# Spreading keys and queries to two head positions on ScalarE instead of GpSimd, in a chunked scan

### What does this kernel compute?

```python
def step(S, inp):
    qi, ki, vi, ei = inp
    kh = jnp.einsum('bchd,bhde->bche', ki, S)
    target = vi - ki
    mu = jnp.mean(kh, -1, keepdims=True)
    rstd = jax.lax.rsqrt(jnp.var(kh, -1, keepdims=True) + EPS)
    kh_hat = (kh - mu) * rstd
    g = w * kh_hat + b - target
    gw = g * w
    v_new = (gw - jnp.mean(gw, -1, keepdims=True) - kh_hat * jnp.mean(gw * kh_hat, -1, keepdims=True)) * rstd
    A = jnp.einsum('bchd,bshd->bhcs', qi, ki)
    A = jnp.where(tri, A, 0.0) * jnp.transpose(ei, (0, 2, 1))[:, :, None, :]
    qh = jnp.einsum('bchd,bhde->bche', qi, S) - jnp.einsum('bhcs,bshe->bche', A, v_new)
    o = qi + _ln(qh, w, b)
    S = S - jnp.einsum('bchd,bche->bhde', ki * ei[..., None], v_new)
    return (S, o)
```

### What does the change do?

ScalarE writes the spread keys and queries, each in two copies (one for each place of two) with a scale taken for each partition from `own_head`. Keys of two chunks ahead follow the copy of the state; queries of two chunks ahead (before: one) come at the end of ScalarE's turn, when TensorE has read the old ones. GpSimd is left with the mask alone, which waits only for its products and for its buffer. The semaphores of keys and queries now count two for each chunk.

```diff
--- before.py
+++ after.py
@@ -1164,20 +1164,6 @@
 
         @block.gpsimd
         def _(pool):
-            pairs = lambda t: t.rearrange("p (f h c) -> p f h c", f=2, h=2)
-            mask = lambda m: m[:].rearrange("p (h c) -> p h c", h=2).unsqueeze(1).broadcast_to([P, 2, 2, C])
-            wide = lambda t: t.unsqueeze(2).broadcast_to([P, 2, 2, C])
-
-            two_heads = lambda t: t.rearrange("p f (h c) -> p f h c", h=2)
-
-            def spread_k(i, u):
-                pool.tensor_tensor(two_heads(k_bd(u)), wide(chunk(kt, i)), mask(S["own_head"]),
-                                   ALU.mult).then_inc(k_ready, 1)
-
-            def spread_q(i, u):
-                pool.tensor_tensor(two_heads(q_bd(u)), wide(chunk(qt, i)), mask(S["own_head"]),
-                                   ALU.mult).then_inc(q_ready, 1)
-
             def cut(i, u):
 
                 pool.wait_ge(products_ready, i + 1)
@@ -1187,35 +1173,40 @@
                                    S["causal"][:].unsqueeze(1).broadcast_to([P, 2, B]),
                                    ALU.mult).then_inc(kq_ready, 1)
 
-            def body(m, u):
-
-                pool.wait_ge(qs_ps, m)
-                pool.wait_ge(k_back_ready, m * 2 + 2)
-                spread_k(m + 2, u)
-                spread_q(m + 1, 1 - u)
-                cut(m, u)
-
-            spread_k(0, 0)
-            spread_k(1, 1)
-            spread_q(0, 0)
-            pool.wait_ge(prep_ps, 1)
-            pool.wait_ge(k_back_ready, 2)
-            spread_k(2, 0)
-            spread_q(1, 1)
             cut(0, 0)
-            body(1, 1)
-            with pool.Fori(1, NC // 2 - 1) as n:
-                body(n * 2, 0)
-                body(n * 2 + 1, 1)
-            pool.wait_ge(qs_ps, NC - 2)
-            spread_q(NC - 1, 1)
-            cut(NC - 2, 0)
-            cut(NC - 1, 1)
+            cut(1, 1)
+            with pool.Fori(1, NC // 2) as n:
+                cut(n * 2, 0)
+                cut(n * 2 + 1, 1)
 
         @block.scalar
         def _(act):
             act.wait_ge(a_in, 32)
             act.activation(one_a[:, :, 0, :], one_a[:, :, 1, :], ACT.Square).then_inc(setup, 1)
+
+            two_heads = lambda t: t.rearrange("p f (h c) -> p f h c", h=2)
+
+            def spread_k(i, u):
+                for h in range(2):
+                    act.activation(two_heads(k_bd(u))[:, :, h, :], chunk(kt, i), ACT.Copy,
+                                   scale=S["own_head"][:, h * C:h * C + 1]).then_inc(k_ready, 1)
+
+            def spread_q(i, u):
+                for h in range(2):
+                    act.activation(two_heads(q_bd(u))[:, :, h, :], chunk(qt, i), ACT.Copy,
+                                   scale=S["own_head"][:, h * C:h * C + 1]).then_inc(q_ready, 1)
+
+            def next_k(i, u):
+
+                act.wait_ge(k_back_ready, i * 2 + 2)
+                if later(i) or i:
+                    act.wait_ge(qs_ps, i)
+                spread_k(i + 2, u)
+
+            def next_q(i, u):
+
+                act.wait_ge(qs_ps, i + 1)
+                spread_q(i + 2, u)
 
             def prepared(i, u):
 
@@ -1238,14 +1229,25 @@
             def body(i, u, more=True):
                 act.wait_ge(s_ps, i)
                 act.copy(state, ps_s[:, 0:2 * DK]).then_inc(state_ready, 1)
+                if later(i) or i < NC - 2:
+                    next_k(i, u)
                 root(i)
                 output(i - 1, 1 - u)
                 if more:
                     prepared(i + 1, 1 - u)
-
+                if later(i) or i < NC - 2:
+                    next_q(i, u)
+
+            spread_k(0, 0)
+            spread_k(1, 1)
+            spread_q(0, 0)
+            spread_q(1, 1)
             prepared(0, 0)
+            act.wait_ge(prep_ps, 1)
+            next_k(0, 0)
             root(0)
             prepared(1, 1)
+            next_q(0, 0)
             body(1, 1)
             with act.Fori(1, NC // 2 - 1) as n:
                 body(n * 2, 0)
@@ -1270,7 +1272,7 @@
 
             def prepare(i, u, next_k=True):
 
-                k_at, q_at, read = at(i + 2), at(i + 1), at(i - 1)
+                k_at, q_at, read = at(i * 2 + 4), at(i * 2 + 2), at(i - 1)
                 pe.wait_ge(zeroed, 1)
                 if next_k:
                     pe.wait_ge(k_ready, k_at)
@@ -1316,7 +1318,7 @@
 
             pe.wait_ge(zeroed, 1)
             pe.matmul(ps_s[:, 0:2 * DK], S["ident"][:], V["zero"], start=True, stop=False, skip_group_check=True)
-            pe.wait_ge(k_ready, 1)
+            pe.wait_ge(k_ready, 2)
             pe.wait_ge(state_ready, 1)
             blocks(halves(ps_kh[0][:, 0:2 * DK]), k_bd(0), halves(state), True, True).then_inc(kh_ps, 1)
             prepare(0, 0)
@@ -1355,7 +1357,7 @@
 
             def turn_k(i, u):
 
-                dve.wait_ge(k_ready, i + 1)
+                dve.wait_ge(k_ready, i * 2 + 2)
                 if later(i) or i >= 2:
                     dve.wait_ge(s_ps, i - 1)
                 for f in range(2):
```

### What does the profiler show before the change?

How to read it: one execution, slowest core, us unless ns; L and a number is a source line. 1 busy time by engine, 2 the same in 40 slices (tenths; PEclk the granted TensorE clock), 3 DMA queues, 4 the chain that set the end, 5 groups by cost and what they waited for, 6 DMA issues and landing times. The chain is left out here.

```text
span 840.8 us, 25713 instructions
## 1 busy us (share of the span) xinstructions
PE 618.6 (74%) x8376; PEld 468.6 (56%) x8377; DVE 444.6 (53%) x1935; ACT 227.7 (27%) x830; POOL 386.9 (46%) x549
## 2 busy tenths in 40 slices
PE   4886999999943982246666666614888999999970
PEld 4664777777732541245555555513756777777750
DVE  4651233222218339279999999987573222222326
ACT  1421333333311541012222222213331333333320
POOL 4265777777520006122222222263056777777730
PEclk8897999999985995555555555555799999999995
DMA  7994222233116111621010000120101322223207
GB/s 261 366 354 124 87 86 92 83 90 66 20 55 235 50 64 35 64 55 25 25 25 25 9 20 21 26 51 0 51 1 29 101 81 84 91 87 85 41 1 249
DMA packets 55431, 69.69 MB, mean 83 GB/s; under 512 B 26294, under 2 KB 47510, under 8 KB 54304
## 3 DMA queue, kind: packets, MB, share of 16 engines
q1 hardware_dynamic: 39216, 37.55, 14.9%
q0 software_dynamic: 12096, 24.95, 10.8%
q10 hardware_dynamic: 4080, 6.69, 2.3%
HBM read 52.35 MB, written 24.90 MB: 92 GB/s over the span
## 5 line engine op out<-in xcount | busy, mean ns | idle before, releaser
L704 PE MATMUL bank<-w_gu,work 128*128 x504 | 188.1, 496 | 2.7 <-ACT work L666 2.5
L1266 PE MATMUL bank<-work 32*32 32x16 f32 x6112 | 120.8, 227 | 83.9 <-issue 30.5
L1266 PEld LDWEIGHTS bank<-work 32*32 32x32 f32 x6112 | 110.5, 152 | 94.1 <-issue 94.1
L626 POOL DMA_INDIRECT res_d<-work,put x126 | 127.2, 1009 | 59.4 <-DVE work L656 39.3
L620 POOL DMA_INDIRECT work<-xln_d,take x126 | 122.5, 972 | 45.4 <-issue 34.8
L649 DVE TENSOR_TENSOR work<-work,bank 128x192 f32<-128x192 f32 x126 | 44.7, 355 | 175.3 <-ACT work L675 175.3
L704 PEld LDWEIGHTS bank<-w_gu,work 128*128 128x128 f32 x504 | 95.0, 193 | 48.0 <-issue 9.4
L675 ACT ACTIVATE work<-bank 128x192 f32<-128x192 f32 x126 | 41.6, 330 | 221.0 <-PE bank L704 221.0
L656 DVE COPY work<-bank 128x256 f32<-128x256 f32 x126 | 53.5, 425 | 75.3 <-PE bank L726 75.3
L1174 POOL TENSOR_TENSOR work<-work,own_head 128x64 f32<-128x64 f32 x64 | 20.6, 323 | 155.1 <-DVE work L1362 141.8
L724 PE MATMUL bank<-w_d,work 128*128 x252 | 75.7, 382 | 0.7 <-DVE work L656 0.7
(11 more groups left out here) (213 smaller groups left out, 964.6 us busy)
## 6 DMA issues: line engine op xcount, KB each, us to landing
w_gu<-w_gu_in SPq DMA_DIRECT2D x3, 3456.0 KB, 25.0
work<-res_d SPq DMA_DIRECT2D x16, 512.0 KB, 6.3
w_d<-w_d_in SPq DMA_DIRECT2D x3, 1152.0 KB, 29.0
xln_d<-work SPq DMA_DIRECT2D x16, 128.0 KB, 1.8
work<-xln_d,take POOLq DMA_INDIRECT x126
res_d<-work,put POOLq DMA_INDIRECT x126, 2.4
w_gu<-w_gu_in ACTq DMA_DIRECT2D x1, 1920.0 KB, 11.7
w_d<-w_d_in SPq DMA_DIRECT2D x3, 576.0 KB, 31.6
```

What stands on the lines that cost most here:

```text
L626: pool.indirect_dma_start(S["res_d"], bass.IndirectOffsetOnAxis(ap=S["put"][:, s:s + 1], axis=0), y[:, s % RING, :], None, bounds_check=la ...
L704: mm = pe.matmul(ps_gu[u % 2][:, 0:2 * I], xt[:, u % 2, f * P:(f + 1) * P], S["w_gu"][:, bass.ds(e, 1), f * 2 * I:(f + 1) * 2 * I], start= ...
L1266: mm = pe.matmul(out[q, f], lhs[q, f], rhs[q, f], start=start and f == 0, stop=stop and f == 1, skip_group_check=True, tile_position=(b, b))
```

### How fast was the old version?

| what | value |
|---|---|
| median of 3 runs | 838.4 us (837.12 to 841.63) |
| profiled execution | 842.6 us, span 840.8 us |
| engines busy over the span | PE 618.6, DVE 444.6, POOL 386.9, ACT 227.7 us |
| busy from 450 to 500 us, in the scan | PE 31.11, DVE 46.18, ACT 11.99, POOL 14.32 of 50 us; PEclk 0.50 |
| one chunk: GpSimd's L1174, L1178, L1186 start | 502.90, 503.18, 503.46 us, 0.32 us each |
| one chunk: ScalarE's L1240, L1236, L1231, L1226 start | 503.21, 504.18, 504.29, 504.45 us, lasting 0.18, 0.20, 0.18, 0.27 us |
| one chunk: TensorE's second group (`prepare`, `with_state`) | 503.75 to 504.80 us, idle 0.38 us before it, until GpSimd's L1178 |
| one chunk: VectorE's last operation for v, L1410 | 505.24 to 505.43 us |
| the same VectorE operation L1405 | 0.22 us at 504.73 |
| VectorE L1381 in all 64 chunks | shortest 177, median 314, longest 355 ns |

### Did it help?

Faster: a run takes 1.2% less time than it did.

The kernel takes 829.82 us (median of 4 runs, 828.01 to 831.51) beside 838.25 us before (4 runs, 837.12 to 841.63): 8.4 us less. The measured ratio is 0.9884 with a 95% interval of 0.9855 to 0.9912; it is not the quotient of the two medians (0.990) and makes 9.7 us less (7.4 to 12.2). The direction was right and the time lies in the range, but the step is 1.7 times the one forecast by the medians and twice by the ratio.

The account below looks back on a forecast made before the run. The prediction took the scan's serial VectorE-TensorE-VectorE loop, 64 chunks of about 3.0 us, as the bound. With 0.28 us a pair given back, a net 0.17 us times 31 pairs made some 5 us: 833.4 us, range 828.5 to 838.5.

Parts of the forecast that it names:

- What would be won: VectorE's L1376 to L1384, without spreads and mask beside them: 0.37 us a pair back, perhaps 0.1 more after the branch.
- The net of 0.17 us a pair: Scan loop: the gain left after the part given back, 0.17 us a pair, times 31 pairs, some 5 us.
- What would be given back: Mask beside VectorE's forming of v: up to 0.17 us a chunk, taken as 0.28 us a pair.
- ScalarE and TensorE can carry it: Four copies of 0.18 to 0.20 us fit ScalarE's gaps; keys perhaps 0.1 us later, within TensorE's 0.6 us slack.
- The way to slower: Copies of 0.4 us or more, late keys, TensorE ending after v: 0.15 us a chunk, about 847 us; slower: chance 0.09.

Follow-up runs that it names:

- the run made for this question: Kernel after plus, per chunk on GpSimd, a 128x1 product and two 128x64 memsets at the spreads' old place: 827.28 us, ratio 0.979, a pair 5.63 us.

### Why the forecast had the right sign and too small a step

**Main cause of the measured gain.** The scan is a serial loop through VectorE, which squares kh, the product of keys and state (x*x), multiplies it once more, and goes on to v, which the next chunk's kh needs. Both products read two operands from SBUF, and of GpSimd's three 128x64 operations a chunk the second spread had stood in the way of x*x (in one chunk of two) and the causal mask in the way of the product behind it (in both). With them gone from that place a pair of chunks takes 5.63 us instead of 6.04, and the product behind x*x takes 184 ns in all 64 chunks instead of 314 in the median. That this is contention and not an earlier or cheaper spread is shown by putting two products that nobody reads and the mask back on GpSimd, with ScalarE still spreading: 5.93 us, 0.30 of the 0.40 us back. The mask alone, put back there, gave 5.80 us. With only the mask taken from that place and all the spreads left on GpSimd, a pair took 5.83 us: half of the gain needs no work on ScalarE.

**What would be won.** The forecast compared chunks with GpSimd busy and idle and took 0.37 us a pair, perhaps 0.1 more behind the loop's branch. It was 0.40: 0.36 in the products and 0.03 behind the branch. This step held. The net of 0.17 us a pair that the forecast goes by does not follow from 0.37 less the 0.28 given back, which is 0.09; it needs 0.08 of the perhaps 0.1.

**What would be given back: the step that failed.** The forecast expected the mask to start as soon as its products were copied, beside VectorE's last steps for v, and charged 0.28 us a pair for it. In the loop the charge was zero: VectorE's three last products for v kept their 0.22, 0.23 and 0.19 us. The term went wrong in two ways.
- The place. The mask began 0.09 us after VectorE had started its last product for v in one chunk and 0.24 us after it in the other, and lay beside two transposes, which kept their 0.30 us. The forecast left ScalarE's and TensorE's times as they had been, but a scaled copy takes 306 ns (not 180 to 200), the pair of key copies 0.53 us, and TensorE's next group started 0.45 and 0.34 us later in the two chunks of a pair (the forecast had perhaps 0.1), so products and mask came later too. The Trainium skill (ScalarE: Activation LUTs, What ACT_TABLE_LOAD costs) gives 186 ns + 0.833 ns an element for an activation and 93 ns more for each per-partition operand; for 32 elements and one such operand that is an estimate of 306 ns, and the trace agrees. With it the delay could have been seen.
- The price. The forecast took one collision of 0.17 us near the scan's end, where the mask had begun 0.01 us ahead of VectorE's product, as the rate for nearly every chunk. The same trace had a cheaper one 2.6 us earlier: a spread 0.09 us ahead, and a product of 0.31 us instead of 0.22.

```profile
541.15 0.32 POOL L1178 TENSOR_TENSOR work<-work,own_head 128x64 f32<-128x64 f32 x1 [1.12 <-PE bank L1266]
541.24 0.31 DVE L1407 TENSOR_TENSOR work<-work 128x64 f32<-128x64 f32 x1
```

The runs show that VectorE pays only when GpSimd's operation has begun before its own, and less the longer before. With the mask held back to x*x it began 0.01 us ahead in one chunk of two (x*x 0.36 us instead of 0.19) and 0.03 us too late for the product behind x*x in the other, which cost nothing: 5.80 us a pair. A product started 0.04 us after one of VectorE's last products for v cost nothing at all, 5.63 us a pair. Where the mask truly ran beside v, with the spreads still on GpSimd, it was 0.09 us ahead in one chunk of two, and cost 0.08 us a pair.

**The sum.** 31 pairs at 0.40 us would be 12.4 us; the scan in the two traces is 11.2 us shorter, and the timed difference is 8.4 us by the medians and 9.7 us by the ratio, with an interval from 7.4 to 12.2 us (838.25 us times 0.0088 and 0.0145). The stages outside the scan, which the change does not touch, move by nearly 4 us between two executions. Why they do was not tried, and it shows in the times: four kernels whose pair takes the same 5.63 us have ratios to before from 0.979 to 0.988. The forecast of 5.0 us lies below the interval because of the term given back alone; without it the same sum reads 11.5 us (31 times 0.37), or 14.0 us with the 0.08 us that it had added. That the time still fell into the forecast's range owes something to luck: the timed step came out smaller than the 11.2 us that the scan lost in the traces.

**ScalarE and TensorE can carry it.** The forecast held that four more copies fit on ScalarE and that TensorE had 0.6 us of slack. Right, but by less than was said. ScalarE is busy 31.33 of 50 us instead of 11.99, four copies a chunk at 306 to 323 ns instead of 0.18 to 0.20 us. TensorE's group ended 0.64 to 0.67 us ahead of v before, and now 0.11 us ahead in one chunk of a pair and 0.03 us in the other. In that other chunk TensorE already began on the next kh 0.08 us later than in the first (0.37 us after VectorE's last product for v had started, not 0.29); the loop did not feel it, since VectorE had its branch and two small operations to do before it could use kh. The way to slower, late keys that make TensorE end after v, was put at copies of 0.4 us or more, and was missed by one tenth of a microsecond.

**The rule behind it.** The Trainium skill (SBUF — State Buffer, Who interferes with whom) says that a VectorE instruction with two SBUF inputs contends with a GpSimd instruction that reads SBUF, and that the order of issue decides which of them waits. The traces agree on both: products with one operand from PSUM kept 0.18 and 0.22 us beside GpSimd's products, products with two from SBUF did not, and the one that came second was the longer. The same page (SBUF — State Buffer, SBUF: two separate sides) of the Trainium skill also says that the one that starts first keeps the shared ports for its whole instruction and that the other blocks. In the records here the loss is smaller: GpSimd's operation is shown with 0.32 us, and VectorE's beginning with it took only 0.17 us more. In the eight traces 262 products of VectorE (x*x, the one behind it and the three last for v) begin within 0.165 us behind a 128x64 operation of GpSimd that reads SBUF. All but one fit an estimate made from them, to within 0.03 us: the product loses about 0.18 us less the time by which GpSimd's operation began first (0.01 us ahead: 0.17 lost; 0.04: 0.13; 0.09: 0.08 to 0.09; 0.14: 0.03; 0.18 and more: nothing), as if such an operation stood in the way for the first 0.18 us of its record. Other sizes were not tried. By the section Who interferes with whom of the Trainium skill a GpSimd operation that only writes does not contend with such a product. Beside the mask that was held back by memsets, a memset began some 0.05 us ahead of x*x 33 times and x*x kept its 0.19 us, which agrees; the run made for this question did not tell the two apart, since there neither products nor memsets began close enough ahead.

### What carries over to other kernels?

In a serial loop on VectorE, look at what GpSimd does during each product of two SBUF operands, and compare that line's shortest and median time over the loop: the difference is what moving or removing the other engine's work can give. Try first to move the GpSimd operation to a place where VectorE has an operand in PSUM, a reduction or a transpose; here moving the mask alone gave half. Before a collision is charged at a new place, follow the moved work through the engines ahead of it with its own duration, and ask which of the two starts first and by how much: only the one that comes second pays, and a single collision in a trace does not give the rate.

### What did the runs show of the hardware that was not expected?

- A few hundredths of a microsecond decide a collision: GpSimd's 128x64 product started at the same moment as VectorE's product of two SBUF operands cost VectorE 0.17 us; started 0.09 us ahead of it, 0.08 to 0.09 us; started 0.03 or 0.04 us behind it, nothing, and GpSimd's record grew from 0.32 to between 0.34 and 0.36 us.
- Two 128x64 GpSimd products a chunk, 0.6 us of GpSimd beside VectorE's chain, were free (5.63 us a pair with and without) where the second began 0.18 us or more before the first product of two SBUF operands, though its record of 0.32 us ran 0.13 us into that product's.
- A ScalarE copy of 128x32 from SBUF with a scale for each partition takes 306 to 323 ns, and two in a row 0.53 us, where the output copy of the same size, from PSUM and without such a scale, takes 167 to 186 ns.
